# Banded attention with a group norm on one core: the second half of the exponents ahead of the keys' copy, the second division ahead of the residual sum

**Profiler page.** The page is one execution under the profiler, slowest core; times in us unless marked ns, Lnnn a source line. Parts: engine busy times, 40 slices in busy tenths (PEclk is TensorE's granted clock), DMA queues, the critical chain, the costliest instruction groups (busy, mean ns, idle before and its releaser), DMA issues.

```text
span 1955.6 us, 100354 instructions
## 1 busy us (share of the span) xinstructions
PE 1922.8 (98%) x43220; PEld 1661.7 (85%) x43220; DVE 1702.5 (87%) x2630; ACT 1077.1 (55%) x2839; POOL 782.7 (40%) x519
## 2 busy tenths in 40 slices
PE   7889999999999999999999999999999999999999
PEld 7768888888888888888888888888888888888887
DVE  8979999999999999999988888888888888888887
ACT  0045555656565565656566565565656556565654
POOL 0034444344434434444444444434444443444432
PEclk9999999999999999999999999999999999999999
DMA  9968766666766667675565645555565555555553
GB/s 391 367 162 232 209 182 188 191 188 171 203 181 177 192 187 190 171 203 140 144 161 142 162 134 159 145 150 155 139 161 136 158 147 146 159 137 159 140 142 99
DMA packets 551737, 342.20 MB, mean 175 GB/s; under 512 B 284320, under 2 KB 547360, under 8 KB 547616
## 3 DMA queue, kind: packets, MB, share of 16 engines
q1 hardware_dynamic: 551712, 341.93, 62.5%
HBM read 203.43 MB, written 67.11 MB: 138 GB/s over the span
## 4 chain that ended last, share of the span: by engine, by line
PE 94%; DMA 2%; DVE 1%; ACT 1%; issue 1%; SPq 0%; POOL 0%; DVEq 0%; ACTq 0%
PE ring L446 82%; PE ps_o L446 11%; DMA stat_x<-in_x 2%; PE ring L457 2%; ACT ps_o L691 0%; DVE moments L841 0%; DVE x_turn L979 0%; DMA k_swap<-k_sb 0%; DVE oT L1017 0%; DVE folded L922 0%; SPq L360 0%; DVE prob L1051 0%; ACT prob L677 0%; DVE stat L934 0%; ACT w_hi L647 0%
## 5 line engine op out<-in xcount | busy, mean ns | idle before, releaser
L446 PE MATMUL ring<-xT,w_hi 128*128 128x512 f32 x3088 | 971.8, 396 | 1.0 <-ACT k_sb L660 0.7
L446 PEld LDWEIGHTS ring<-xT,w_hi 128*128 128x128 f32 x3088 | 561.1, 188 | 118.4 <-ACT k_sb L660 1.1
L446 PE MATMUL ring<-xT,w_lo 128*128 128x512 f32 x1544 | 607.0, 393 | 0.0
L691 ACT ACTIVATE ps_o<-score,peak 128x64 f32<-128x64 f32 x2032 | 505.0, 306 | 183.5 <-DVE oT L1017 177.4
L698 ACT ACTIVATE oT<-ps_o 128x1024 fp32r<-128x1024 f32 x127 | 130.7, 1029 | 576.0 <-PE ps_o L446 576.0
L772 POOL TENSOR_TENSOR res<-res,b_out 128x1024 f32<-128x1024 f32 x128 | 308.8, 2412 | 300.3 <-DMA res<-in_x 300.3
L785 POOL CAST xT<-x_turn 128x1024 fp32r<-128x1024 f32 x127 | 132.0, 1039 | 721.1 <-PE ring L446 713.9
L446 PE MATMUL ring<-wo_hi,oT 128*128 128x256 f32 x2064 | 374.7, 277 | 1.1 <-DVE oT L1017 0.6
L446 PEld LDWEIGHTS ring<-xT,w_lo 128*128 128x128 f32 x1544 | 289.9, 188 | 65.1
L446 PEld LDWEIGHTS ring<-wo_hi,oT 128*128 128x128 f32 x2064 | 321.0, 188 | 7.5 <-ACT q_sb L668 1.2
L787 POOL TENSOR_TENSOR xT<-x_turn,xT 128x1024 fp32r<-128x1024 f32 x127 | 303.1, 2387 | 10.2
(11 more groups left out here) (93 smaller groups left out, 1910.3 us busy)
## 6 DMA issues: line engine op xcount, KB each, us to landing
xr<-in_x SPq DMA_DIRECT2D x512, 128.0 KB, 3.1
res<-in_x SPq DMA_DIRECT2D x128, 512.0 KB, 4.0
out<-res SPq DMA_DIRECT2D x127, 512.0 KB, 3.1
k_swap<-k_sb SPq DMA_DIRECT2D x256, 144.0 KB, 2.4
stat_x<-in_x SPq DMA_DIRECT2D x32, 1024.0 KB, 7.3
nat_x<-in_x SPq DMA_DIRECT2D x32, 1024.0 KB, 6.1
q_swap<-q_sb SPq DMA_DIRECT2D x256, 128.0 KB, 2.4
w_in<-in_w_in_t SPq DMA_DIRECT2D x1, 768.0 KB, 7.5
```

The source lines that it names most:

```text
L446: return pe.matmul(o, l, r, start=start, stop=stop)
L691: last = act.activation(exps[:, n // BB, n % BB], score[:, n], ACT.Exp, bias=peak[:, n:n + 1], scale=-1.0)
```

**Starting point.**

| what | before |
|---|---|
| median of 3 runs | 1962.61 us (1962.4 to 1964.35) |
| the profiled execution's own time | 1957.44 us |
| its span | 1955.6 us |
| TensorE busy with matmuls | 1922.8 us, 98% |
| VectorE busy | 1702.5 us, 87% |
| ScalarE busy | 1077.1 us, 55% |
| GpSimd busy | 782.7 us, 40% |
| DMA, share of 16 engines | 62.5% |
| mean of one instruction, L1047 sum, L1051 product, L1056 transpose (VectorE) | 681, 691, 712 ns |
| mean of one instruction, L1033 `keep_y_row` (VectorE), two a step | 683 ns |
| TensorE busy between 200 and 1900 us | 399.63 of 400, 400.00 of 400, 399.68 of 400, 500.00 of 500 us |

**Task.**

```python
# x: (2, 128, 256, 256) float32, channels last; 4 heads of 64, band of 16
def _L0_conv_ref(x, w_in, b_in, w_out, b_out, band):
    x2 = x.reshape(B * T, F, C)                 # 256 rows of 256 tokens
    q, k, v = split(x2 @ w_in.T + b_in)         # each into 4 heads
    scores = einsum('bhid,bhjd->bhij', q, k) / sqrt(D)
    scores = where(abs(i - j) <= band, scores, -inf)
    attn = softmax(scores)
    out = einsum('bhij,bhjd->bhid', attn, v)
    return out.reshape(...) @ w_out.T + b_out

x = x + _L0_conv_ref(_gn(x), ...)   # _gn: group norm, 32 groups, over each of the 2 images
```

**Patch.** ScalarE issues `exponent(t, 1)` before `keep_k(t + 1)` instead of behind it, and VectorE issues `divide_exps(t, 1)` before `keep_y(t - 1)` instead of behind it. No instruction is added, removed or resized.

```diff
@@ ScalarE, step
                     if at_step(t, HALF - 1):
 
                         act.wait_ge(w_low_made, 3)
+                exponent(t, 1)
+                if exists(t + 1):
                     keep_k(t + 1)
-                exponent(t, 1)
                 if at_step(t, HALF - 2):
                     split_w(1, 1)
 
@@ VectorE, step
                 divide_exps(t, 0)
                 take_nats(units[1:])
                 gather_rest(t)
+                divide_exps(t, 1)
                 if later(t - 1):
                     keep_y(t - 1)
-                divide_exps(t, 1)
```

**Predicted.** The prediction took TensorE to bound the steady steps; 126 steps times a 1.27 us wait for k_swap, 160 us, gave about 2121 us. It expected 2120 us, between 2072 and 2140 us, with chance 0.94 for slower.

**After the run.** Slower: a run takes 6.7% more time than it did.

| what | before | after |
|---|---|---|
| median, each of 4 runs | 1963.07 us (1962.4 to 1964.35) | 2093.57 us (2093.4 to 2096.54) |
| ratio to before, 95% interval | | 1.0666 [1.0653, 1.0679] |
| the profiled execution's own time | 1957.44 us | 2093.46 us |
| its span | 1955.6 us | 2091.7 us |
| steady step, near 1400 us (ScalarE's copies of the output two steps apart, halved) | 14.28 us | 15.33 us |

What follows compares the result with a forecast made beforehand.

Steps and rivals of the forecast that it cites:

- TensorE bounds the steady steps and the change can only lose: TensorE, busy almost without a break from 200 to 1900 us, leaves almost nothing to gain; delays beyond slack lose time.
- The shift of k by 1.92 us: On ScalarE, the second eight exponents run ahead of k's copy, so k is kept about 1.92 us later.
- The slack of 0.65 us: Before the scores: k_swap's chain allows them at about 1419.3, they start at 1419.95, so 0.65 us is free.
- the wait repeats in every step: TensorE's wait doesn't wear off: the next exponents hang on the scores through weighing, the output's copy and its low part.
- The sum of 1.27 us a step, 160 us: TensorE's wait before the scores: about 1.27 us of the 1.92 us, over 126 steps 160 us, giving about 2121 us.
- if the 0.36 us overlaps with other waits, 0.9 us a step, 2077 us: Between k_swap's landing and the scores: overlap of the 0.36 us cuts the loss to 0.9 us a step; no separate chance.
- the swaps really land some 1.3 us earlier than this chain gives: At k_swap's landing: slack takes the whole shift, time stays at 1962 us; chance 0.04 for the same.
- VectorE's part is hidden: On VectorE, second division and keep_y end near 1420.0, while k_swap holds the scores until 1421.2, so they cost nothing.

**Why the prediction was right, and where its sum was too large.**

**Main cause.** The loss of 130.5 us (1963.07 to 2093.57 us, ratio 1.0666) comes from ScalarE's half: k is copied out of PSUM 1.92 us later, so the transfers that bring it to `k_swap` land later than TensorE wants to start the next scores, and in each of some 126 steps TensorE waits. Two runs show it from both sides. With only ScalarE's reordering the kernel took 2098.45 us; with the scores moved off that landing (they read k_sb in its place, the transfers still made and waited for behind the scores) the same kernel took 1966.22 us, against 1959.94 us of the kernel before beside it.

**That TensorE bounds the steady steps and the change can only lose: right.** TensorE was busy for all of 1400 to 1900 us before, and for 469.88 us of these 500 us after; its busy time over the whole span moved by 15 us only. The loss is idle time, not work.

**The shift of k by 1.92 us: right.** The trace after has exactly this between the end of q's copy and the start of k's.

**The slack of 0.65 us, used up first: right in kind, too small in size.** With four exponents ahead of k in place of eight, half of the delay (0.96 us), the kernel took 1975.45 us against 1960.69 us: 0.12 us a step, where a loss in proportion would have been 65 us. The delay that costs nothing is thus about 0.96 - 0.12 = 0.84 us.

**That the wait repeats in every step: right.** The next exponents hang on the late scores, so the loop from scores to scores closes, at 15.35 us in the trace against 14.28 us of work, and no later step catches up.

**The sum of 1.27 us a step, 160 us: too large.** The step went from 14.28 to 15.33 us, so 1.05 us, which is 132 us over 126 steps; 130.5 us were measured, 1.04 us a step. The mis-sized term is the free part of the delay, put at 0.65 us and measured at 0.84 us in the run with four exponents. The trace before has the missing 0.19 us. Of these 0.03 us are rounding: the second k_swap issue starts 0.63 us after 1415.86, and 2.42 and 0.36 us more give 1419.27, 0.68 us ahead of the scores at 1419.95. The other 0.16 us the prediction left out: SyncE's queue was still issuing the q_swap transfers until 1415.82 when k was kept at 1415.68, so the first k_swap issue came only at 1415.86, 0.18 us behind k. After the change the queue is free and the issue follows k by 0.02 us. That 0.16 us of the delay ran alongside issues that k had to wait for anyway; the prediction moved the issue by the full delay. With 0.68 and 0.16 us free, 1.08 us a step are left, 136 us, and the two profiled executions are 136 us apart (1957.44 and 2093.46 us). The measured 2093.57 us lies inside the range of 2072 to 2140 us, 26 us under the likeliest case.

**The rival "if the 0.36 us overlaps with other waits, 0.9 us a step, 2077 us": not what happened.** The time between landing and scores, taken as 0.36 us, is fully there after the change, 0.32 and 0.37 us in two steps. The smaller loss came mostly from the queue.

**The way to end not slower, "the swaps really land some 1.3 us earlier than this chain gives": not what happened.** They landed 2.44 to 2.46 us after the second issue began, where 2.42 us was taken.

**That VectorE's part is hidden: right, but only together with ScalarE's half.** With VectorE's reordering alone a single run took 2139.2 us, more than the whole change: the second division then waits for exponents that still come late, and the residual sum behind it, which the scores need too, comes later with it. In the whole change the exponents start 3.07 us after the first ones in place of 4.21 us, so 1.14 us earlier, and the sum is in time for scores that k_swap holds anyway. With that hold taken away the whole change took 1999.96 us against 1966.22 us without VectorE's half, so 34 us of it lay hidden. The rest, 144 of its 178 us, is 126 steps times the 1.14 us. The prediction put the sum's end near 1420.0 with scores held until 1421.2, and called it hidden; the trace after has 1.0 us between them (1424.07 to 1425.08).

**What to carry to other kernels.**

Before moving work ahead of something in an engine's program, follow what that thing feeds to the engine that bounds, through copies, issues and landings, and compare the last link with the moment at which it is needed: an engine that is 55% busy can still have only 0.8 us to give. Where two reorderings touch the same step, price each alone and both together: here VectorE's reordering alone cost 178 us, ScalarE's alone 138 us, and both together 130 us. ScalarE's takes 144 of VectorE's 178 us away by making its exponents earlier, and the wait for k_swap hides the other 34 us. When two pieces of work change places, each moves by the length of the other: here k by the 1.92 us of the exponents, the exponents by the 1.14 us of k's copy. Look in the queue for issues that the delayed one waits behind anyway: that part of a delay costs nothing, 0.16 us a step here.

**What the runs showed of the hardware.**

Two transfers of 144 KB between partitions of SBUF, issued one behind the other on one queue (0.63 us apart), landed 2.46 us after the second issue began, so 3.09 us after the first. Issued at the same moment from two engines, the last landed after 3.13 us, and by the medians from 1100 to 1900 us one after 2.5 us and the other after 3.1 us. What a second queue saved in issuing, the transfers gave back. This agrees with the Trainium skill, DMA: Bandwidth & Descriptors, section "Rules for kernel authors", which says not to bother with splitting a transfer over partition halves, as both halves share the same engines.
